# When the value matmuls of an attention block change sides: a planner that leaves two slots between, where it can

**Profiler page.** One profiled execution on the slowest core, in us unless ns is written; L12 is line 12 of the kernel. 1 busy time (PEld: TensorE's weight loads), 2 busy tenths in 40 slices (PEclk: granted clock), 3 DMA queues, 4 the chain that ended last, 5 costly groups with the idle time before them and its releaser, 6 DMA issues.

```text
span 2101.0 us, 42935 instructions; the slowest of 8 cores (2081.9 to 2101.0 us)
## 1 busy us (share of the span) xinstructions
PE 2027.7 (97%) x17888; PEld 968.3 (46%) x17888; DVE 791.5 (38%) x986; ACT 1908.8 (91%) x2098; POOL 118.1 (6%) x118
## 2 busy tenths in 40 slices
PE   3999899899999999999999999999999999999998
PEld 1444344444445554444445454444445554444443
DVE  1354345555584566322432232222431232223402
ACT  0699899899999999999999999999999999999630
POOL 0000110000020000010120000010300000010300
PEclk9999999999999999999999999999999999999999
DMA  9843773544765445433411112233311112243278
GB/s 167 200 153 119 129 213 118 103 124 139 177 177 166 151 146 183 140 125 104 128 37 41 46 56 71 91 136 96 101 31 42 56 46 91 81 144 112 74 222 268
DMA packets 146993, 252.50 MB, mean 120 GB/s; under 512 B 51696, under 2 KB 55024, under 8 KB 145904
## 3 DMA queue, kind: packets, MB, share of 16 engines
q1 hardware_dynamic: 142336, 228.78, 36.7%
q0 software_dynamic: 4464, 20.97, 4.8%
HBM read 222.45 MB, written 35.65 MB: 123 GB/s over the span
## 4 chain that ended last, share of the span: by engine, by line
PE 83%; ACT 10%; issue 4%; DMA 3%; DVE 1%; another core or an unknown queue 0%; POOL 0%; POOLq 0%; DVEq 0%; SPq 0%
PE psO L800 36%; PE psF L692 22%; ACT PT L837 10%; PE psS L781 9%; PE psS L777 9%; PE psS L738 4%; DMA Wv_sb<-Wv 2%; PE psF L738 2%; DMA ring<-wq 1%; PE psS L756 0%; DVE A L1008 0%; DVE x L887 0%; DVE rec L1002 0%; DVE stats L915 0%
## 5 line engine op out<-in xcount | busy, mean ns | idle before, releaser
L837 ACT ACTIVATE PT<-psS 128x1024 bf16<-128x1024 f32 x2048 | 1883.8, 1066 | 85.0 <-PE psS L781 78.1
L800 PE MATMUL psO<-PT,V 64*128 64x512 bf16 x8192 | 1295.7, 377 | 6.6 <-remote 6.2
L777 PE MATMUL psS<-Q,K 64*128 64x512 bf16 x2048 | 771.7, 377 | 15.1 <-ACT PT L837 12.2
L781 PE MATMUL psS<-Q,K 64*128 64x512 bf16 x2048 | 771.7, 377 | 0.0
L800 PEld LDWEIGHTS psO<-PT,V 64*128 64x128 bf16 x8192 | 432.5, 94 | 460.4 <-PE psO L800 99.5
L777 PEld LDWEIGHTS psS<-Q,K 64*128 64x128 bf16 x2048 | 191.3, 93 | 231.2 <-ACT PT L837 145.8
L692 PE MATMUL psF<-x1T,ring 64*128 64x512 bf16 x1536 | 271.5, 376 | 0.1
L692 PE MATMUL psF<-ring,hT 64*128 64x512 bf16 x1536 | 258.9, 376 | 0.5 <-issue 0.3
L781 PEld LDWEIGHTS psS<-Q,K 64*128 64x128 bf16 x2048 | 191.4, 94 | 46.8
L1002 DVE RECIPROCAL rec<-o_sb 64x128 f32<-64x128 f32 x248 | 208.8, 903 | 4.7 <-DVE o_sb L991 0.5
L890 DVE TENSOR_SCALAR hT<-psF,b1c 128x512 bf16<-128x512 f32 x96 | 67.7, 747 | 314.6 <-PE psF L692 314.6
(11 more groups left out here) (73 smaller groups left out, 789.7 us busy)
## 6 DMA issues: line engine op xcount, KB each, us to landing
ring<-wq SPq DMA_DIRECT2D x200, 512.0 KB, 3.8
Wch<-W SPq DMA_DIRECT2D x128, 512.0 KB, 5.4
wq<-qout SPq DMA_DIRECT2D x64, 256.0 KB, 5.1
Q<-qs SPq DMA_DIRECT2D x64, 128.0 KB, 3.8
x<-x POOLq DMA_DIRECT2D x16, 512.0 KB, 7.5
y<-x SPq DMA_DIRECT2D x14, 512.0 KB, 3.6
xT<-xT POOLq DMA_DIRECT2D x4, 1024.0 KB, 33.6
qs<-stg SPq DMA_DIRECT2D x32, 128.0 KB, 2.4
```

What stands on the lines that cost most here:

```text
L777: mm = e.matmul(psS[:, at:at + 512], K[0:64, g * 128:g * 128 + 128], Q[0:64, q:q + 512], start=True, stop=True, tile_position=(0, 0))
L781: e.matmul(psS[:, at + 512:at + 1024], K[64:128, g * 128:g * 128 + 128], Q[64:128, q:q + 512], start=True, stop=True, tile_position=(64, 0 ...
L800: return e.matmul(psO[:, half * 512:half * 512 + 512], V[lo:lo + 64, v:v + 128], PT[lo:lo + 64, at:at + 512], start=(g == 0 and first and ...
L837: e.activation(PT[:, (s % PTR) * 1024:(s % PTR) * 1024 + 1024], psS[:, (s % 2) * 1024:(s % 2) * 1024 + 1024], AF.Exp, scale=SOFT_SCALE)._w ...
```

**Old kernel.**

| | us |
|---|---|
| timed runs | 2105.02, 2388.73, 2424.64 |
| the profiled execution, its time | 2102.62 |
| span of its slowest core (all: 2081.9 to 2101.0) | 2101.0 |
| granted TensorE clock of the cores in it | 0.995 to 0.999 of full speed |
| PE busy | 2027.7 (97%) |
| ACT busy | 1908.8 (91%) |
| DVE busy | 791.5 (38%) |
| chain that ended last | PE 83%, ACT 10%, issue 4%, DMA 3% |

**Computes.**

```python
def reference(x, Wq, bq, Wk, bk, Wv, bv, Wo, bo, W1, b1, W2, b2):
    # x: (2, 8192, 1024) f32; 16 heads of 64
    Q, K, V = (x @ Wq + bq) * scale, (x @ Wk + bk) * scale, x @ Wv + bv
    # every head of every batch entry is a reshaped 64 x 8192 slab of Q, K, V
    w = softmax(matmul(Qr, Kr))
    a = matmul(w, Vr).reshape(B, L, D)
    x = layernorm(x + a @ Wo + bo)
    Wq1, Wq2 = ternary(W1), ternary(W2)      # clip(round(W / mean|W|), -1, 1)
    h = relu(x @ Wq1.T + b1)                 # 1024 -> 4096
    return layernorm(x + h @ Wq2.T + b2)
```

**Patch.** The variable `since` counts the slots (filler, or the scores at the start of a step) since the last value unit. As before, a unit that changes sides is not placed with no slot between. New is that with only one slot between, its due step counts as one step later when the planner chooses between it and filler: filler then goes first, if there is some to be had, unless the unit is late by the extended rule. Nothing else is edited; as the plan is drawn up slot by slot, everything behind a moved unit can move too, and the other engines' plans (evacuations, divisions, quantization) follow from it.

```diff
-    credit = 0.0
+    credit, since = 0.0, 0
     for s in range(TOTAL + DRAIN):
-        row, kind = [], ""
+        row, kind, since = [], "", since + 1
...
             value = (u < len(UNITS) and s >= STEPS * UNITS[u][0] + 2 * UNITS[u][1] + 3 and clock >= value_free
-                     and not (kind == "value" and u % 8 == 4))
+                     and not (u % 8 == 4 and since == 0))
...
-            if value and (not fill or due[u] <= s + len(row) / 3):
+            late = 1.0 if u % 8 == 4 and since < 2 else 0.0
+            if value and (not fill or due[u] + late <= s + len(row) / 3):
                 row.append(UNITS[u])
-                kind = "value"
+                kind, since = "value", 0
                 u += 1
...
             elif fill:
                 row.append(G)
-                kind = "fill"
+                kind, since = "fill", since + 1
```

**After the run.** The edit hardly moved the run time (-0.37%).

| | before | after |
|---|---|---|
| time, median | 2104.90 us | 2097.61 us |
| ratio, 95% interval | | 0.9963 (0.9945 to 0.9980) |
| span of the slowest core in the profile | 2101.0 | 2093.6 |
| span of its fastest core | 2081.9 | 2082.6 |

The change is faster by 0.4%, 7 to 8 us. Executions in which one die ran at a lower granted clock are left out of the ratio but not of the medians; the 2388.73 us that stood first for the kernel before was the median of a few that had such ones among them.

A forecast was written before the change was run, and what follows sets the result against it. The prediction took ScalarE's exponentials to set the pace, with TensorE close to its limit; 2102 us less 6 us of freed TensorE time gave 2096 us, between 2072 and 2118, with chance 0.89 for within 2%.

The forecast's parts named there:

- ScalarE sets the pace: Steps with scores: 219 exponentials of 0.913 us fill each 200 us; TensorE's slots fit underneath with a little room.
- A second slot frees perhaps 30 us of TensorE: Switches of sides: a second slot between frees perhaps half of TensorE's loss of about 60 us, so 30 us.
- the difference between dense and sparse stretches, 60 us: TensorE's pairs: 0.2183 us in the densest stretch, 0.2257 us in the sparsest, about 60 us in 1900 us of steps.
- The weight loads' 0.34 us a wait, 99.5 us together: Value matmuls' weight loads idle at 293 side changes; most of it the load engine's, under a running matmul.
- A fifth of it, 6 us, turns into time: Steps in which TensorE is last: only there do the freed 30 us shorten the kernel, about a fifth, 6 us.
- Moved units will not make ScalarE wait for buffers: Ring of ten PT buffers: moved units are at most one step late, so ScalarE should not wait for them.

**Why the prediction was right, and its reason was not.**

Forecast were 2096 us, within 2%, with a gain of 6 us; measured were 2097.61 us and a gain of 7 to 8 us. The size agrees by luck: the time did not come from where the prediction took it.

**The cause of the outcome.** The change gains because it shifts other work by accident. Its new order of slots ends one group of filler a step earlier, and the planner of the side work answers by putting the quantization of the feed-forward weights, with its 512 KB loads, mostly 3 to 5 steps later. On the slowest core, two stalls near 245 and 413 us, in which TensorE stops while DMA is slow, came to 16.5 us before and to 6.4 us after. With that shift alone, and TensorE's order untouched, the kernel took 2099.48 us, 0.9952 (0.9931 to 0.9972) of the time before; with the new order and the shift undone 2108.32 us, 0.9988 (0.9964 to 1.0011). With the raw weights' loads cut to an eighth, the kernels with and without the change had the same ratio to the kernel before, 0.9954.

**"ScalarE sets the pace": half right.** The 219 exponentials in each 200 us, before and after, say that the freed time of TensorE does not come through, and the weight loads of the scores that waited for ScalarE rose from 609 to 1158. But TensorE had less room than was read from this. With the exponentials cut to three quarters of their columns, ScalarE was busy for 175 of 200 us, and there were still 219 of them: outside the stalls TensorE alone took 0.915 us a step, where the whole kernel took 0.920 us. A constant rate shows that something paces the steps, and not that it is one engine alone.

**"A second slot frees perhaps 30 us of TensorE": mis-sized.** It was bounded by the difference between dense and sparse stretches, 60 us, and half of that was taken. The starts of the matmuls give 0.023 to 0.030 us lost at a switch with one slot between, 321 times, and 5 to 7 us freed; where the exponentials were cut, so that ScalarE hid nothing, the change took 6 us off the steps outside the stalls. The weight loads' 0.34 us a wait, 99.5 us together, lay nearly wholly under running matmuls, as the prediction said, and more so than it allowed for.

**"A fifth of it, 6 us, turns into time": the term that failed.** In the steps without a stall (intervals up to 1 us) the mean from one exponential to the next fell from 0.9183 to 0.9174 us, 0.0009 us by 2048 steps, or 1.9 us. A longer stop near 1040 us took that back: there TensorE waits for an eviction of the output projection, and the stop grew by 1.6 us on the best core and 3.1 us on the slowest. It is in each profile that has the new order of slots and all the exponentials' columns (2.3 to 4.2 us a core) and in none with the old order (0.7 to 1.0 us). So from the first exponential to the last the best cores take 1884.7 us before and 1884.1 us after, and their spans are 2081.9 and 2082.6 us: by the mechanism that was forecast, the change is worth under 1 us.

**What was missing** is a term for work that is planned from the plan. The prediction took the side engines' plans as fixed, though the description of the change says that they follow. And it looked at the slowest core alone, core 0, whose 2101.0 us hold two stalls that core 4, at 2081.9 us, does not have. A comparison of those two before any change would have shown that most of the 19 us between them lie in the two stalls, and not at the switches. The stalls' 5.60 us of TensorE ("issue") and 6.4 us of ScalarE ("remote") stand among the waits of the kernel before, and the prediction has no term for them.

**"Moved units will not make ScalarE wait for buffers": right.** ScalarE's waits for scores stayed at 9 or 10 in all on the slowest cores, and after the change none for a value unit is among them there.

**Open.** Shown is that the first stall is a late fetch of instructions (the loss grows with the gap between two fetches, from 0.1 us at 20.6 us to 8.0 us at 30.4 us), that it goes with the loads of raw weights (with them cut it was gone on seven of eight cores), and that a shift of the quantization makes it smaller. The second stall, in which ScalarE and TensorE stop together, shrank after the change to 0.9 us on the slowest core but stayed at 7.1 us with the quantization shifted alone and with the loads cut. Both engines wait there for signals of TensorE's own matmuls, some 6.5 us late; what holds them is not in the trace, and no run isolated it. The two kernels in which it stayed still gained as much: the sum of the two stalls on their slowest cores fell from 16.5 us to 8.6 and 7.2 us. A likely common cause is untested. In both stalls DMA is slow (core 0 moved 20 GB/s near 245 us, where it had moved 132, and 48 near 413 us, where it had moved 179). All 196 DMA packets of the kernel before that took over 5 us between 80 and 1970 us ran at most 23.9 us behind, or 0.6 us ahead of, a store of 512 bytes in values of 4 bytes, which the quantization issues twice on each core. The shift moves these stores too, and no run leaves them out. The shift was not tried at other distances, so nothing says that this is the best place.

**What to carry to other kernels.**

Compare the cores of one execution before the two kernels: where the best core does not move and the slowest does, the change has not worked on the path that it was made for. When a schedule is computed, diff all that is computed from it (here 126 chunks of side work moved because a group of filler ended one step earlier), and cross the parts: new order with old side work, old order with new. Two such runs showed here what the traces only suggested. A weight load's wait is not TensorE's loss; the distance between the starts of matmuls is.

**What the runs showed of the hardware.**

TensorE can run dry of instructions in the middle of a fully unrolled kernel: a 16 KB fetch that came 30.4 us after the one before, where 14 us are usual and 20.6 to 23.8 us did no harm, stopped it for 5.60 us while DMA moved 20 GB/s in place of 132. The stop costs more than its length, 8.0 us in the steps, since the granted clock fell behind it: in the first 4 us after the stall pairs of matmuls started 0.43 us apart, in place of 0.216, which is the 1.2 GHz level in place of 2.4. The Trainium skill, "TensorE: Matmul & The Clock Gate", section "Wait — 56ns, not 53.3ns?", gives 426.7 and 215.7 ns for 512 columns at the two levels, and the trace agrees.

The wait at a switch of sides, with one slot between, cost TensorE 0.023 to 0.030 us, though the weight load stood for 0.34 us; with two slots between, the pairs started 0.216 us apart, and nothing was lost.
